# Macaron block on eight cores: turning by transfers, dense scores and streamed tiles in place of turning on TensorE

**Trace summary.** How to read it: one execution, slowest core, us unless ns; L and a number is a source line. 1 busy time by engine, 2 the same in 40 slices (tenths; PEclk the granted TensorE clock), 3 DMA queues, 4 the chain that set the end, 5 groups by cost and what they waited for, 6 DMA issues and landing times.

```text
span 2201.9 us, 35898 instructions; the slowest of 8 cores (2189.0 to 2201.9 us)
## 1 busy us (share of the span) xinstructions
PE 1885.9 (86%) x13876; PEld 1197.6 (54%) x13876; DVE 819.0 (37%) x1509; ACT 525.5 (24%) x1121; POOL 47.0 (2%) x46
## 2 busy tenths in 40 slices
PE   3966786868888989989898999998889969998998
PEld 2743443435566666666666666666334437555554
DVE  4055242433434444444444444444311142224322
ACT  2222322222222222222222222222000012232221
POOL 1000000000000000000000000000000000000000
PEclk9988897989999999999999999999999979999999
DMA  9912213217662305050505032155496880122211
GB/s 191 172 60 87 77 58 86 87 58 160 163 115 31 45 11 68 7 68 11 68 7 70 10 45 34 24 78 81 161 258 198 209 135 1 58 77 115 96 58 58
DMA packets 145033, 186.94 MB, mean 85 GB/s; under 512 B 3680, under 2 KB 132704, under 8 KB 133728
## 3 DMA queue, kind: packets, MB, share of 16 engines
q0 software_dynamic: 81696, 58.76, 20.4%
q1 hardware_dynamic: 62736, 125.84, 17.3%
q10 hardware_dynamic: 432, 0.05, 0.0%
HBM read 180.99 MB, written 62.39 MB: 111 GB/s over the span
## 4 chain that ended last, share of the span: by engine, by line
PE 58%; DVE 20%; ACT 8%; DMA 7%; issue 5%; DVEq 1%; SPq 0%; ACTq 0%; POOLq 0%
PE R L352 18%; PE R L669 13%; PE R L923 9%; ACT Praw L773 6%; PE R L439 5%; PE R L407 5%; DVE lnb L296 4%; DVE att L770 4%; DVE Pn L780 4%; DMA Xa<-x 3%; PE R L658 3%; DVE PTs L799 2%; DVE Qb L680 2%; PE R L806 2%; DMA Ob<-od 2%
## 5 line engine op out<-in xcount | busy, mean ns | idle before, releaser
L658 PE MATMUL R<-wvS,xn2T 128*128 128x256 bf16 x2176 | 266.7, 277 | 4.1 <-ACT Kb L675 4.1
L352 PE MATMUL R<-xnTa,W1a 128*128 128x384 bf16 (+1 forms) x1536 | 261.5, 330 | 5.4 <-ACT xnTa L323 5.4
L669 PE MATMUL R<-xn2T,wkS 128*128 128x384 bf16 (+1 forms) x1536 | 252.9, 318 | 0.0
L352 PE MATMUL R<-xnTc,W1c 128*128 128x384 bf16 (+1 forms) x1536 | 238.4, 314 | 3.5 <-ACT xnTc L323 3.5
L923 PE MATMUL R<-Wo,Ob 128*128 128x512 bf16 x1024 | 227.3, 384 | 14.6 <-DMA Ob<-od 14.6
L669 PE MATMUL R<-xn2T,wqS 128*128 128x384 bf16 (+1 forms) x1536 | 238.3, 309 | 0.0
L773 ACT ACTIVATE Praw<-pS,att 128x384 f32<-128x384 f32 (+1 forms) x256 | 147.3, 575 | 377.1 <-DVE att L770 364.9
L658 PEld LDWEIGHTS R<-wvS,xn2T 128*128 128x128 bf16 x2176 | 208.8, 99 | 36.6 <-issue 12.3
L352 PEld LDWEIGHTS R<-xnTa,W1a 128*128 128x128 bf16 x1536 | 148.9, 101 | 92.2 <-issue 22.0
L669 PEld LDWEIGHTS R<-xn2T,wkS 128*128 128x128 bf16 x1536 | 144.9, 98 | 87.3 <-issue 12.2
L669 PEld LDWEIGHTS R<-xn2T,wqS 128*128 128x128 bf16 x1536 | 145.2, 98 | 77.2 <-issue 11.8
(11 more groups left out here) (73 smaller groups left out, 1516.0 us busy)
## 6 DMA issues: line engine op xcount, KB each, us to landing
Xa<-x SPq DMA_DIRECT2D x17, 1024.0 KB, 13.3
x1d<-Xa SPq DMA_DIRECT2D x16, 1024.0 KB, 4.0
Xc<-x1d SPq DMA_DIRECT2D x16, 1024.0 KB, 15.1
y<-Xc SPq DMA_DIRECT2D x16, 1024.0 KB, 4.0
x2d<-Xc SPq DMA_DIRECT2D x11, 1024.0 KB, 6.2
Xc<-x2d SPq DMA_DIRECT2D x11, 1024.0 KB, 10.2
wkS<-wk POOLq DMA_DIRECT2D x8, 1024.0 KB, 12.8
wqS<-wq POOLq DMA_DIRECT2D x8, 1024.0 KB, 20.0
```

The costliest lines, as they stand in the source:

```text
L352: tok = p.mm(lambda en, c=c: en.matmul(bank[:, 0:w], slot[:, c * 512 + (e % 4) * 128: c * 512 + (e % 4 + 1) * 128], xnT[:, c * w:(c + 1) * ...
L658: tok = p.mm(lambda e, c=c: e.matmul(bank[:, 0:256], xn2T[g][:, c * src_w + k * 128: c * src_w + (k + 1) * 128], wvS[s][:, c * 256:(c + 1) ...
L669: tok = p.mm(lambda e, c=c: e.matmul(bank[:, 0:w], wS[:, c * 256 + k * 128: c * 256 + (k + 1) * 128], xn2T[g][:, c * src_w: c * src_w + w] ...
```

**Timings so far.**

- time, median of 3: 2206.22 us (2205.23 to 2206.22)
- profiled execution, slowest core: 2201.9 us (cores 2189.0 to 2201.9)
- TensorE busy: 1885.9 us (86%), 13876 matmuls
- VectorE busy: 819.0 us (37%)
- ScalarE busy: 525.5 us (24%)
- GpSimd busy: 47.0 us (2%)
- mean granted TensorE clock of that core: 0.953
- chain that ended last: PE 58%, DVE 20%, ACT 8%, DMA 7%, issue 5%
- moved by DMA: 186.94 MB, mean 85 GB/s

**Task.**

```python
B, S, D, HEADS, HD = 4, 4096, 2048, 16, 128       # x is [B, S, D] float32

def ffn(x):                                        # x is layer-normed
    h = relu(x @ W1 + b1)                          # [.., 2048]
    alpha = softmax(h @ W2 + b2)                   # 8 experts
    vx = einsum('krd,bsd->bskr', V, x)             # 8 x rank 64
    uvx = einsum('kdr,bskr->bskd', U, vx)
    return einsum('bsk,bskd->bsd', alpha, uvx)

def attention(x):                                  # x is layer-normed
    q, k, v = x @ Wq, x @ Wk, x @ Wv               # 16 heads of 128
    bid = arange(S) // 64
    mask = where(abs(bid[:, None] - bid[None, :]) <= 2, 0, -1e30)
    attn = softmax(q @ k.T * 128 ** -0.5 + mask)
    return (attn @ v) @ Wo

x = x + 0.5 * ffn(layernorm(x))
x = x + attention(layernorm(x))
x = x + 0.5 * ffn(layernorm(x))
```

**Patch.**

- Turns. Except for the first five tiles of the first norm, the normed tiles, z and the softmax weights P are turned by transposing transfers on the queue of SyncE. The second norm's tiles are stored as they are and turned on their way back in; likewise the third norm's.
- Scores. Each head of a unit is one matmul of 128 queries by 384 keys; two small memsets a unit overwrite the corners outside the band.
- Norms. One tile at a time, the root as a power of -0.5 on GpSimd; the last norm is taken in the output stage, from x2 while it is in SBUF.
- Groups. K, Q and V take tiles in groups of 4, 4, 3, 3, 3; the last layer four groups of 4. The first layer keeps its groups; its first two groups start tile by tile in a fixed order (START).
- Schedule of attention. Units are put by a clock of estimated piece times; spread (normalize and turn) comes at least 2.2 us after scores, values at least 6.5 us after spread. There are three PTs, six ost, and two banks for values.
- Transfers. Weights are laid out so that each partition's part of a load is one run; W1 comes in 16 parts. O, x1 and x2 move by tiles. Stores of x1 and later loads of x go by GpSimd's queue, loads of x1 in the output stage by ScalarE's.

```diff
+    def turn(self, sem, dst, src, *tokens):
+        self.wait("sync", *tokens)
+        sem.n += 16
+        self.queue["sync"].append(("op", lambda e: e.dma_start_transpose(dst, src), sem, 16))
+        return (sem, sem.n)
...
-            root = p.op("scalar", lambda e: e.activation(sd[:, 3:3 + n], sd[:, 0:n], AF.Sqrt),
-                        ready)
-            p.op("vector", lambda e: e.reciprocal(sd[:, 6:6 + n], sd[:, 3:3 + n]), root)
+            root = p.op("gpsimd", lambda e: e.tensor_tensor(
+                sd[:, 1:2], sd[:, 0:1], warm[:, 0:1], ALU.pow), ready)
...
-        def zturn(self, z, tok):
-            bank, done = transposes(lambda j: z[:, j * 128:(j + 1) * 128], 4, [tok])
-            self.zt.give(z, done)
-            zT, free = self.zT.take()
-            end = p.op("scalar", lambda e: e.copy(
-                zT[:, :], pT[:, bank * 1024: bank * 1024 + 512]), done, *free)
-            tbank["ended"][bank] = end
-            return zT, end
+            k, free = self.zT.take()
+            end = p.turn(S(f"zT{k}"), view(zTb[k], 0, (128, 4), (1, 128)), z[:, :], got, *free)
+            self.zt.give(z, end)
+            return k, end
...
+    def ln1_turn(t):
+        g, i = gi(t)
+        s, tok = normed[t]
+        w = GROUPS[g][1] * 128
+        end = p.turn(S(f"t1_{t % 3}"), view(xnTa[g % 2], i * 128, (w, 16), (1, 128)),
+                     xna[s][:, :], tok, first.v_done[g - 2])
...
+    START = [(0, 0, 0, 1), (0, 1, 0, 1), (0, 0, 1, 2), (0, 1, 1, 2), (0, 2, 0, 2),
+             (0, 0, 2, 3), (0, 1, 2, 3), (0, 2, 2, 3), (0, 3, 0, 3), (0, 4, 0, 3), (0, 5, 0, 3),
+             (1, 0, 0, 2), (1, 1, 0, 2), (1, 2, 0, 2), (1, 3, 0, 2), (0, 6, 0, 3), (1, 4, 0, 2),
+             (1, 5, 0, 2), (0, 7, 0, 3), (1, 6, 0, 2), (1, 7, 0, 2)]
+    START += [(g, e, 0, 3 - g) for e in range(8, 16) for g in range(2)]
...
+    def turn_xn2(t, src, *tokens):
+        g = KGROUP_OF[t]
+        a, n = KGROUPS[g]
+        last_e = [3, 7, 10, 13, 15][g]
+        more = (first.v_done[NG - 1],) if g == 4 else ()
+        xn2T_tok[t] = p.turn(S(f"xnk{t}"), view(xn2T[g], (t - a) * 128, (n * 128, 16), (1, 128)),
+                             src, first.w1_done[(NG - 1, last_e)], *tokens, *more)
...
             for h in range(2):
-                for half in range(2):
-                    lo = max(c0, 64 * half)
-                    hi = 320 + 64 * half
-                    key = (t - 1) * 128 + lo
-                    tok = p.mm(lambda e, h=h, half=half, lo=lo, hi=hi, key=key: e.matmul(
-                        pS[64 * half:64 * half + 64, h * 512 + lo: h * 512 + hi],
-                        Qb[s][:, h * NQ * 128 + t * 128 + 64 * half:
-                              h * NQ * 128 + t * 128 + 64 * half + 64],
-                        Kb[s][:, h * NT * 128 + key: h * NT * 128 + key + hi - lo],
-                        start=True, stop=True), last=(h == 1 and half == 1))
+                tok = p.mm(lambda e, h=h: e.matmul(
+                    pS[:, h * 512 + c0: h * 512 + 384],
+                    Qb[s][:, h * NQ * 128 + t * 128: h * NQ * 128 + (t + 1) * 128],
+                    Kb[s][:, h * NT * 128 + key: h * NT * 128 + key + w],
+                    start=True, stop=True), last=(h == 1))
+            p.op("vector", lambda e: e.memset(
+                bass.AP(pS, 320, [[1024, 64], [512, 2], [1, 64]]), NEG), tok)
+            if not j0:
+                p.op("vector", lambda e: e.memset(
+                    bass.AP(pS, 64 * 1024, [[1024, 64], [512, 2], [1, 64]]), NEG))
...
-        def turn():
-            p.wait("tensor", kept["nm"], PT_ended[0])
-            for h in range(2):
-                for j in range(j0, 3):
-                    o = h * 384 + j * 128
-                    tok = p.mm(lambda e, o=o: e.transpose(
-                        pPT[:, o:o + 128], Pn[b][:, o:o + 128], idb[:, :]),
-                        last=(h == 1 and j == 2))
-            pn_free[b] = tok
...
-            PT_ended[0] = kept["pt"] = p.op("vector", lambda e: e.tensor_copy(out, src), tok)
+                kept["pt"] = p.turn(S(f"pt{b3}"), view(PTs[b3], 0, (128, 6), (1, 128)),
+                                    Pn[b][:, :], nm, pt_free[b3], *seam_free)
+            pn_free[b] = kept["pt"]
...
+    def plan_units(slot, pr, g):
+        lo, hi = UNITS_AFTER[g]
+        step = 20.0 / (hi - lo)
+        for i, t in enumerate(range(lo, hi)):
+            k = at_time(max(clock[slot] + i * step, s_time[0] + 4.3), slot)
+            s_time[0] = clock[k]
+            scores, spread, values = unit(pr, t)
+            put(k, scores)
+            k2 = at_time(clock[k] + 2.2, k + 1)
+            put(k2, spread)
+            put(at_time(clock[k2] + 6.5, k2 + 1), values)
...
+    def ln3(t):
+        x = Xc[xslot[t]]
+        kr = norm.stats(x, x2_add[t])
+        tok = norm.apply(kr, x, xn3, *(xn3_free or ost_store))
+        return tok
```

More of the change, by code:

```diff
@@ L182, in view, with rows @@
         return bass.AP(t, off, [[t.ap().ap[0][0], 128], *[list(d) for d in dims]])
-    W1a = [at(f"W1a{s}", 16384 * s, 8192, BF16) for s in range(4)]
+    def rows(dram, t):
+        return dram[t * 128:(t + 1) * 128, :]
+    W1a = at("W1a", 0, 32768, BF16)
     Va = at("Va", 65536, 8192, BF16)
     Ua = at("Ua", 81920, 8192, BF16)
[L188 to L202, removed]
+    Xa = [at(f"Xa{s}", 98304 + 8192 * s, D, F32) for s in range(8)]
+    xnTa = [at(f"xnTa{s}", 163840 + 12288 * s, 16 * 384, BF16) for s in range(2)]
+    xna = [at(f"xna{s}", 188416 + 4096 * s, D, BF16) for s in range(3)]
+    koff = [0, 16384, 32768, 45056, 57344]
+    xn2T = [at(f"xn2T{g}", koff[g], 16 * 128 * KGROUPS[g][1], BF16) for g in range(NK)]
+    slab = [106496, 131072]
     wkS = [at(f"wkS{s}", slab[s], 4096, BF16) for s in range(2)]
@@ L232, in tiny @@
         return t
+    hTb = [tiny(f"hT{s}", 512, BF16) for s in range(3)]
+    ztb = [tiny(f"zt{s}", 512, BF16) for s in range(2)]
+    zTb = [tiny(f"zT{s}", 512, BF16) for s in range(5)]
     W2b = tiny("W2b", 128, BF16)
@@ L265, in build_nc @@
         cst[name] = p.dma("scalar", S("c_" + name), dst[:, :], src[:, :])
+    half = p.op("gpsimd", lambda e: e.memset(warm[:, 0:1], -0.5))
     tbank = {"at": 0, "ended": [None, None]}
[L270 to L280, removed]
@@ new lines, in build_nc, with pe_turn @@
+    norm = Norm()
+    def pe_turn(b, tok, dst, n, i):
+        for half in range(2):
+            bank = tbank["at"]
+            tbank["at"] = 1 - bank
+            p.wait("tensor", tbank["ended"][bank], cst["idb"], tok)
+            for j in range(8):
+                c = half * 8 + j
+                done = p.mm(lambda e, bank=bank, j=j, c=c: e.transpose(
+                    pT[:, bank * 1024 + j * 128: bank * 1024 + (j + 1) * 128],
+                    b[:, c * 128:(c + 1) * 128], idb[:, :]), last=(j == 7))
+            out = view(dst, half * 8 * 128 * n + i * 128, (128 * n, 8), (1, 128))
+            src = view(pT, bank * 1024, (128, 8), (1, 128))
+            end = p.op("scalar", lambda e, out=out, src=src: e.copy(out, src), done)
+            tbank["ended"][bank] = end
+        return done, (end,)
@@ L475, in build_nc, with X, load_x @@
-    Uatok = p.dma("gpsimd", S("ua"), view(Ua, 0, (D, 4), (1, D)), w_rows(duf, 0))
-    for t in range(3, 7):
-        load_x(t, W1atok[0] if t < 5 else W1atok[1])
-    first = Layer(W1a, W1atok, Va, Vatok, Ua, Uatok, hTa, zta, zTa, banks5)
-    first.second = 1
-    xn_pool_a = Pool(xna)
-    ln1, ln2 = Norm(0, xn_pool_a), Norm(1, xn_pool_a)
+    x_tok = {}
+    x1_tok = {}
+    ln2_apply = {}
+    xn2_tok = {}
+    x_add = {}
+    def X(t):
+        return Xa[t % 8]
+    def load_x(eng, t, *tokens):
+        old = (ln2_apply[t - 8], x1_tok[t - 8]) if t >= 8 else ()
+        x_tok[t] = [p.dma(eng, S(f"dxa{eng[0]}{t % 8}"), X(t)[:, :], rows(dx, t), *old, *tokens)]
@@ new lines, in build_nc, with load_w1, load_vu @@
+    x_tok[0] = [p.dma("sync", S(f"dx0{h}"), Xa[0][:, h * 1024:(h + 1) * 1024],
+                      dx[0:128, h * 1024:(h + 1) * 1024]) for h in range(2)]
+    for t in range(1, 5):
+        load_x("sync", t)
+    W1atok = [None] * 16
+    def load_w1(e):
+        W1atok[e] = p.dma("gpsimd", S(f"w1_{e}"), W1a[:, e * 2048:(e + 1) * 2048], rows(dw1, e))
+    def load_vu(sb, dram, name, *tokens):
+        return [p.dma("gpsimd", S(f"{name}{h}"), sb[:, h * 4096:(h + 1) * 4096],
+                      dram[:, h * 4096:(h + 1) * 4096], *tokens) for h in range(2)]
@@ L484, in build_nc @@
+    for e in range(2):
+        load_w1(e)
+    cst["w2p"] = p.dma("gpsimd", S("c_w2p"), W2b[:, :], dw2[:, :])
+    for e in range(2, 8):
+        load_w1(e)
+    Vatok, Uatok = [], []
+    first = Layer(GROUPS, W1a, W1atok, Va, Vatok, Ua, Uatok, banks5,
+                  lambda g, e, lo: e == 0 and lo == 0 and g != 1)
+    staging = Pool(range(3))
     xnT_tok = {}
@@ L507, in build_nc, with gi, ln1_begin, ln1_pe @@
-    x_add = {}
-    x1_tok = {}
-    ln2_apply = {}
-    xn2_tok = {}
+    def gi(t):
```

(258 more changed lines are left out.)

779 lines of the change are left out of this document (253 added, 526 removed).

**Effect.** New time over old: 0.8803, so faster.

The changed kernel takes 1942.57 us (median of 4, 1941.2 to 1946.59) against 2206.22 us before: 0.8803 of the time before, 95% interval 0.8784 to 0.8822, so 264 us or 12% less. The forecast was 1878 us, with a range from 1800 to 1965 us. In some executions of a kernel the cores of one die show a lower granted clock and take several per cent longer; every time and ratio here leaves them out.

What follows compares the result with a forecast made beforehand. The prediction took TensorE, busy 86% of the span, to bound the kernel. It summed 143 us of work, 170 us of waits and 15 us of clock to 328 us off 2206, giving 1878 us, range 1800 to 1965 us.

Steps and rivals of the forecast that it cites:

- 143 of work: TensorE's own line: matmul work removed by P's turn, the normed tiles' turns and the scores, 143 us in sum.
- Turns off TensorE, 64 + 57 us: TensorE: turning P by matmul goes entirely, 64.2 us; of the normed tiles' turns only 80 matmuls stay, about 57 us go.
- Scores, 22 us: Attention: two 384-column matmuls a unit replace four 320-column ones, 768 columns for 1280, saving about 22 of 55.5 us.
- Waits, 170 of 212 us: TensorE's waits on turned P, hTa and xna: 212 us, 170 counted as gained, the rest returning as transfer waits.
- 88.5 us behind hTa: TensorE's wait while square roots, for which VectorE is late, hold ScalarE in order; to go with the root on GpSimd.
- 26.2 us on xna: TensorE's wait on xna, claimed to fall mostly with the turns, 26.2 us.
- 97.0 us on the turned P: Attention: values wait 97.0 us for the turned P's copy; the new schedule's slack and third PTs buffer were to remove it.
- slack of 6.5 us: Attention: over 6.5 us between spread and values, claimed large enough that a turning transfer's landing got no row.
- DMA engines are mostly idle in attention: Attention: reason given, with the schedule's slack, for holding a late turned P unlikely.
- What removed the 88.5 us: Wait behind hTa: square roots hold ScalarE in order; moving the root to GpSimd was to remove its 88.5 us.
- Clock, 15 us: From 120 to 240 us TensorE is busy 80.24 us at clock 0.84, 67 us at full clock; 15 us counted in all.
- The strongest counter-case, a turned P 3.2 us late in every unit: Attention: P queued in order with O's stores, 410 us of waiting, 2290 us in all; chance of slower 0.05.

**Why the forecast had the direction and overrated the size.**

The change makes the kernel 264 us faster since TensorE has less to do and stands less in the first layer: on the slowest cores that stage alone gave 163 of the 257 us between the two traces, the last layer 47, attention only 45. What kept it from the forecast 328 us is above all attention, where the turn of P by transfers collides with the weight loads. With the loads of a pair spread over the pair and nothing else altered the time falls by another 56 to 59 us; with P alone turned on TensorE again it falls by 66 us, to 1876 us. So the turn of P by transfers, as it is timed here, is a loss inside a gain.

The time came out in the range, but not each part of the sum. The forecast took 158 us off TensorE's busy time (143 of work, 15 by the clock) and 170 us off its waits. Measured between the two traces, with some 20 us for the missing records, it is about 128 us of busy time (1885.9 to 1738.0 us on the page) and 129 us of idle time.

- **Turns off TensorE, 64 + 57 us: the work went, its price was set too high.** The row of P's turn (64.2 us busy) is gone, and of 63.7 us for normed tiles 7.0 us stay; the 11.8 us for z are gone too. But a row's busy time overlaps with its neighbours' (in the kernel before the rows of TensorE add up to 2027 us, while it was busy for 1886 us). From start to next start the turn of a unit's P took 0.33 us, so 42 us for 128 units, and that of a normed tile 0.89 us (core 7, from 319.53 us), so 40 us for the 45 tiles that no longer pass TensorE; both are estimates from these steps. Of 121 us some 82 were to be had.
- **Scores, 22 us: right.** The changed kernel with the scores as four banded matmuls again is 22 us slower by the ratios, and TensorE is busy in attention for 819.6 us in place of 798.0 us with equal waits. The busy time of the scores' own rows hides it, 61.5 us before and 64.5 us after: with banded scores 0.09 us of a unit's price falls on the matmuls ahead of them (1.84 us in place of 1.74 for the same 16). In all a unit's scores cost 0.49 us banded and 0.33 us dense. The Trainium skill, "TensorE: Matmul & The Clock Gate", section "Part 3: Packing small matmuls — row/col tiling", says that matmuls on different tiles of the array can run concurrently; the trace shows little gain by it: at the pace of the dense form (768 columns in 0.33 us) the 1280 columns of the banded one would be 0.55 us, an estimate, against 0.49 us measured.
- **Waits, 170 of 212 us: this is the step that failed.** The 88.5 us behind hTa (the output of W1's blocks, written by ScalarE) fell to 0.7 us, and the 26.2 us on xna (the normed tiles) to 15.5 us. But the 97.0 us on the turned P did not go; they became 126.1 us. All together 212 us became 142 us, a gain of 69 us where 170 had been counted. That the sum was not missed by 100 us is luck: waits that the forecast had not counted went too, and all of TensorE's waits together fell from 311 to 196 us. The slack of 6.5 us that the new schedule leaves between the turn of P and its use was judged against a transfer on idle DMA engines. The trace shows what it meets: 2.8 us to landing as a median, but 20.4 us behind three loads of 1 MB. That comes once in a pair, with 13 to 17 us of standing. The forecast gave as its reason that the DMA engines are mostly idle in attention: true on average (a share of 0.31 before), false just where a pair begins.
- **What removed the 88.5 us: half right.** The forecast credited the move of the root to GpSimd. In the kernel before that move alone is worth 62 to 65 us over the whole kernel (ratio 0.9706): the wait behind hTa goes, but 64 us come back as waits for the norm. In the changed kernel moving the root back costs 22 to 28 us in all, of which only 7 us are in the first layer. There the norm is taken tile by tile between blocks of W1, and VectorE waits 37.2 us for tiles of x over the kernel in place of 99.6 us, so a root on ScalarE holds up little (4.2 us on hT). Either measure takes away the wait behind hTa; the two do not add. With the root ScalarE also loses most of its table loads (ACT_TABLE_LOAD, 1.28 us each): 20 before, 1 in the changed kernel, 14 with the root back. That is 26 us of ScalarE before, against 178 us that it stood in the first layer before a root or its table load, waiting for VectorE. The two effects of the move were not tested apart.
- **Clock, 15 us: about right in the first layer, missed in attention.** The first layer's clock rose from 0.89 to 0.98. TensorE's busy time fell there by 46 us on the median core, of which the turns of normed tiles and z are some 27 us by such steps; about 19 us are left for the clock, an estimate. Attention's clock fell from 0.99 to 0.93. Most of that lies in idle time, where it costs nothing (0.58 and 0.50 in the idle stretches); the cost is the work behind a wait, at 0.68 for 7 us. With P on TensorE the clock is 0.97 to 0.99 there, and the busy time less the 42 us of turning is 18 us shorter.
- **The strongest counter-case, a turned P 3.2 us late in every unit: the right mechanism, a turn that comes late, in another shape.** Not every unit is a little late; twelve are, by up to 17.1 us, 126 us in all and not 410.

The Trainium skill, "Advanced Engine Details and Errata", section "X-Bar Transpose (TRN2)", says that transposing DMAs are as fast as regular ones. On idle engines the trace roughly agrees: the turn of a unit's P (192 KB) lands after 2.8 us and a 64 KB store of O after 1.8 us. What decided here was neither, but what else was under way. "DMA: Bandwidth & Descriptors" of the Trainium skill, section "Queues, rings and completion order", says that each DMA engine takes its queues in turn, packet by packet; by that a small transfer should slip between the packets of a large one. The trace shows 20.4 us for it, close to the landing of the third load (21.9 us as a median over the kernel), and the measurement decides.

Open: why one turn behind the loads waits for almost all of them, and whether it is the turning or merely the smallness of the transfer that suffers. No plain small transfer was put on a critical path at that place. Open also is which share of the first layer's 163 us belongs to its new start, and why with the root back on ScalarE attention and the output stage took 18 us longer.

**What to carry to other kernels.**

A transfer put in place of work on the busiest engine is free only if it lands in time at the worst moment, not at the median: look for the bulk loads that start beside it, and space them out before anything else. If a wait comes from two instructions standing too close in the program's order, move them apart first; here that gave all that the transfer was to give, with the turn still on TensorE. Two cures for the same wait are worth one: measure each alone before adding them. And price work by the step from its neighbours' start to its neighbours' start, not by the busy time of its row: here the turn of P counted 64 us and cost 42, and the scores' row hid a gain of 21 us.

**What the runs showed of the hardware.**

- Three loads of 1 MB issued within 2 us kept the DMA share at 0.99 to 1.04 for about 20 us at 146 to 197 GB/s, and a turning transfer issued 2.2 us after the last of them landed after 20.4 us in place of 2.8.
- Issuing can block too: SyncE spent 11.66 us on issuing one turn in that stretch against a median of 1.2 us, and 36.59 us once where normed tiles were turned beside slab loads. Everything behind it in that queue stood.
- TensorE's granted clock was 1.00 in the 5 us in which it went idle, 0.58 and 0.50 in the next two stretches of 5 us without work, and 0.68 in the first 7 us of work after.
- Four matmuls on alternating halves of the columns (64 queries by 320 keys) give way to the next after 0.39 us, two on all columns (128 by 384) after 0.33 us; and the 16 matmuls ahead of the four take 1.84 us, where ahead of the two they take 1.74 us.
- Six matmuls with the identity (128 by 128) give way to the next after 0.33 us, while they count as busy for 0.50 us.
